# A graph attention kernel: 20 of its 782 tiles of edge rows gathered from x instead of from the table, 1/std applied in the centring, base sums moved into the first softmax

### Which function is being tuned?

```python
h = maximum(layernorm(x), 0)                    # no scale and no shift
h_src, h_dst, h_edge = h @ W_src.T, h @ W_dst.T, edge_attr @ W_edge.T     # 4 heads of 32
e_src, e_dst, e_edge = head sums of h_src*attn_src, h_dst*attn_dst, h_edge*attn_edge
a  = edge_softmax(leaky_relu(e_src[src]  + e_dst[dst]), dst)
a2 = edge_softmax(leaky_relu(e_edge      + e_dst[dst]), dst)
out = x + h_dst + segment_sum(a * h_src[src], dst) + segment_sum(a2 * h_edge, dst)
```

### Which lines change?

Twenty more tiles join the 49 of the nodes in the first phase: for each of the first 20 tiles of edges (all 16 of chunk 0 and 4 of chunk 1) GpSimd gathers the 128 rows of x by the source index at the start of the kernel, and they are normalised and projected as the nodes are, straight into the buffer of gathered rows. The number of indirect DMAs stays 782, 762 of them from the table. The division by the standard deviation moves from the copy of the projected rows into the centring, which VectorE and ScalarE now do for the nodes (GpSimd takes two of four for the gathered tiles), so two projected tiles are copied at once. The hidden rows (`ht`) now lie in the later buffers, so that chunk 0 can be projected at once. The base sums run inside the steps of chunk 0 as one addition for each quad, 4 quads within its softmax and 9 after it; their stores, and the load of the base rows, go with them. Part of the marks, and the order check, are done later (the check in the step of chunk 45). The loads of indices move ahead.

```diff
+RAW = 20
...
+        cells = node_tiles + RAW
+        bn = sb("bn", [P, cells, 6])
+        moments = sb("moments", [P, cells, 2])
+        spread = sb("spread", [P, 3, cells])
...
-        ht = he_memory[:, 0:node_tiles * P].rearrange("p (t f) -> p t f", f=P)
-
-        line = rows[:, BUFS - 1, :, :].rearrange("p t f -> p (t f)")[:, 0:tiles + 1].bitcast(I32)
-        line_steps = msg_memory[:, 4 * tiles:5 * tiles]
+        ht_homes = [m.rearrange("p t f -> p (t f)") for m in (he[:, 1, :, :], xe[:, BUFS - 1, :, :], he[:, BUFS - 1, :, :])]
+
+        def ht(t, n=1):
+
+            home, o = (t // TILES, t % TILES) if t < 3 * TILES else (2, t - 2 * TILES)
+            return ht_homes[home][:, o * P:(o + n) * P]
...
+        table_quads = len(quad)
+
+        def mine(who, b):
+
+            if b < table_quads:
+                shares = {"v": (0, 1), "a": (2, 3), "g": ()}
+            else:
+                shares = {"v": (0,), "a": (1,), "g": (2, 3)}
+            return [j for j in shares[who] if j < len(quads_all[b])]
+
+        def raw_rows(t):
+            c, k = divmod(t - node_tiles, TILES)
+            return rows[:, c, k, :]
+
+        def cell_in(t):
+            return xn[:, t, :] if t < node_tiles else raw_rows(t)[:, 0:P]
+
+        def cells_out(two):
+            n = len(two)
+            if two[0] < node_tiles:
+                return rows_out[:, two[0]:two[0] + n, :]
+            c, k = divmod(two[0] - node_tiles, TILES)
+            return rows[:, c, k:k + n, :]
+
+        def cell_ht(b, t):
+            return ht(t) if t < node_tiles else ht_raw[:, b % 2, t - quads_all[b][0], :]
+
+        def raw_tiles(c):
+
+            return max(0, min(TILES, RAW - c * TILES)) if isinstance(c, int) else 0
+
+        def fetched(c, i, q):
+
+            return 16 * (TILES * i + gathers(c) - raw_tiles(q))
...
+            for c in range(2):
+                if raw_tiles(c):
+                    load_idx(c, c)
...
-                if b == len(quad) - 4:
-                    load(0, 0, 0)
+            load(0, 0, 0)
+            for c in range(BUFS):
+                if not raw_tiles(c):
+                    load_idx(c, c)
...
+                if isinstance(c, int) and c == 1:
+                    store_base(fills[0])
+                    sp.wait_ge(S["b_proj"], 2 * TILES // QUAD)
+                    load_edges(2, 0, 2)
+                    for some in fills[1:]:
+                        store_base(some)
+                    return
+                if isinstance(c, int) and c == 2:
+                    sp.wait_ge(S["base_out"], 16 * (len(fills) + 1))
+                    for n in range(3):
+                        load_base(n, 0, n)
+                    sp.wait_ge(S["fill_out"], 16 * (len(fills) + 1))
+                else:
+                    hold(S["result_ready"], c - 2)
+                    load_base(c, i, q)
+                store_windows(c - 2)
...
-            def center(b):
-
-                g_.wait_ge(S["node_mv"], quad[b][-1] + 1)
-                wait(g_, S["n_turned"], b - 1)
-                for t in quad[b][2:]:
-                    last = g_.tensor_scalar(normal[:, b % 2, t % QUAD, :], xn[:, t, :], moments[:, t, 0:1], None,
-                                            ALU.subtract)
-                last.then_inc(S["normed_g"], 1)
-
-            for b, some in enumerate(quad):
-                if len(some) > 2:
-                    center(b)
+            def raw_gather(r):
+                c, k = divmod(r, TILES)
+                g_.indirect_dma_start(out=rows[:, c, k, 0:P], out_offset=None, in_=x[:, :],
+                                      in_offset=bass.IndirectOffsetOnAxis(ap=idx[:, c, k:k + 1], axis=0)
+                                      ).then_inc(raw_sem[r // QUAD], 16)
+
+            for c in range(2):
+                if raw_tiles(c):
+                    g_.wait_ge(idx_in[c], 16)
+                    g_.nop(nofuse=True)
+                    for k in range(raw_tiles(c)):
+                        raw_gather(c * TILES + k)
+
+            for b, some in enumerate(quads_all):
+                if mine("g", b):
+                    g_.wait_ge(S["shift_ready"], b + 1)
+                    wait(g_, S["n_turned"], b - 1)
+                    for j in mine("g", b):
+                        last = g_.tensor_scalar(normal[:, b % 2, j, :], cell_in(some[j]), moments[:, some[j], 0:1],
+                                                spread[:, 2, some[j]:some[j] + 1], ALU.subtract, ALU.mult)
+                    last.then_inc(S["normed_g"], 1)
             g_.wait_ge(S["table_out"], 16 * (len(quad) + 1))
 
             def step(c, i, q):
                 g_.wait_ge(idx_in[q], 16 * (i + 1))
-                if isinstance(c, int) and c == BUFS - 1:
-                    g_.wait_ge(S["unfit_ready"], 1)
                 wait(g_, S["msg_ready"], 2 * (c - BUFS + 1))
                 g_.nop(nofuse=True)
-                for t in range(gathers(c)):
+                for t in range(raw_tiles(c), gathers(c)):
...
+                if isinstance(c, int) and c == 1:
+                    pe.wait_ge(S["base_added"], len(quad))
...
+                if isinstance(c, int) and c == 0:
+                    node_base(early_base[0])
+                    node_base(early_base[1])
                 turn_logits(c)
                 sums_of(0, 4, 6)
                 gather_ends(c)
...
-                act.wait_ge(S["var_ready"], b + 1)
-                part = bass.ds(quad[b][0], len(quad[b]))
-                act.activation(spread[:, 1, part], spread[:, 0, part], ACT.Sqrt).then_inc(S["std_ready"], 1)
+                act.wait_ge(S["node_mv"], quads_all[b][-1] + 1)
+                if b == 0:
+                    act.wait_ge(S["eps_set"], 2)
+                part = bass.ds(quads_all[b][0], len(quads_all[b]))
+                act.activation(spread[:, 1, part], moments[:, part, 1], ACT.Sqrt, bias=eps[:, 0:1]
+                               ).then_inc(S["std_ready"], 1)
+
+            def node_center(b):
+                some = quads_all[b]
+                if not mine("a", b):
+                    return
+                act.wait_ge(S["shift_ready"], b + 1)
+                wait(act, S["n_turned"], b - 1)
+                for j in mine("a", b):
+                    last = act.activation(normal[:, b % 2, j, :], cell_in(some[j]), ACT.Identity,
+                                          bias=spread[:, 0, some[j]:some[j] + 1], scale=spread[:, 2, some[j]:some[j] + 1])
+                last.then_inc(S["normed_a"], 1)
...
-                act.wait_ge(S["inv_ready"], b + 1)
-                for t in quad[b]:
-                    k = t // 2
-                    if t % 2 == 0:
-                        act.wait_ge(S["n_proj"], k + 1)
-                    o = (t % 2) * 2 * P
-                    act.activation(rows_out[:, t, :], pair_ps[k % len(pair_ps)][:, o:o + NROW], ACT.Copy,
-                                   scale=spread[:, 2, t:t + 1]).then_inc(S["node_rows"], 1)
-
-            for b in range(len(quad)):
+                for n, two in enumerate(pairs_of[b]):
+                    k = pair_of[b] + n
+                    act.wait_ge(S["n_proj"], k + 1)
+                    both = pair_ps[k % len(pair_ps)][:, :].rearrange("p (j c) -> p j c", j=2)
+                    act.activation(cells_out(two), both[:, 0:len(two), 0:NROW], ACT.Copy
+                                   ).then_inc(S["node_rows"], len(two))
...
-                v.wait_ge(S["node_mv"], some[-1] + 1)
+
+            def node_center(b):
+                some = quads_all[b]
                 part = bass.ds(some[0], len(some))
-                v.tensor_scalar(spread[:, 0, part], moments[:, part, 1], EPS, None, ALU.add).then_inc(S["var_ready"], 1)
-                wait(v, S["n_turned"], b - 1)
-                for t in some[:2]:
-                    last = v.tensor_scalar(normal[:, b % 2, t % QUAD, :], xn[:, t, :], moments[:, t, 0:1], None,
-                                           ALU.subtract)
-                last.then_inc(S["normed_v"], 1)
-
-            def node_inv(b):
-                part = bass.ds(quad[b][0], len(quad[b]))
                 v.wait_ge(S["std_ready"], b + 1)
                 v.reciprocal(spread[:, 2, part], spread[:, 1, part]).then_inc(S["inv_ready"], 1)
+                v.wait_ge(S["inv_ready"], b + 1)
+                v.wait_ge(S["node_mv"], some[-1] + 1)
+                v.scalar_tensor_tensor(out=spread[:, 0, part], in0=moments[:, part, 0], scalar=-1.0, in1=spread[:, 2, part],
+                                       op0=ALU.mult, op1=ALU.mult).then_inc(S["shift_ready"], 1)
+                wait(v, S["n_turned"], b - 1)
+                for j in mine("v", b):
+                    last = v.tensor_scalar(normal[:, b % 2, j, :], cell_in(some[j]), moments[:, some[j], 0:1],
+                                           spread[:, 2, some[j]:some[j] + 1], ALU.subtract, ALU.mult)
+                last.then_inc(S["normed_v"], 1)
...
```

(170 more changed lines are left out.)

98 lines of the change are left out of this document (60 added, 38 removed).

### What did one profiled run look like?

One profiled execution on the slowest core, in us unless ns is written; L12 is line 12 of the kernel. 1 busy time (PEld: TensorE's weight loads), 2 busy tenths in 40 slices (PEclk: granted clock), 3 DMA queues, 4 the chain that ended last, 5 costly groups with the idle time before them and its releaser, 6 DMA issues.

```text
span 1047.1 us, 21530 instructions
## 1 busy us (share of the span) xinstructions
PE 896.9 (86%) x5548; PEld 747.5 (71%) x5548; DVE 790.5 (75%) x2141; ACT 333.8 (32%) x768; POOL 754.8 (72%) x814
## 2 busy tenths in 40 slices
PE   6669888888899889898889888979988989889896
PEld 6658777777677677677677777767767767767784
DVE  8767886776777777678677777777777867867675
ACT  6233332233233233233233323323323323332240
POOL 5477777777777777777777777777777777777760
PEclk9879999999999999999999999999999999999898
DMA  9696454454445445445445444444544544544420
GB/s 247 181 345 175 117 166 120 116 147 137 114 125 161 114 121 165 114 119 157 124 116 160 124 114 139 147 114 122 163 114 118 164 117 116 154 130 117 122 62 16
DMA packets 116171, 143.80 MB, mean 137 GB/s; under 512 B 39856, under 2 KB 97072, under 8 KB 109872
## 3 DMA queue, kind: packets, MB, share of 16 engines
q1 hardware_dynamic: 90688, 88.99, 26.7%
q0 software_dynamic: 25024, 54.50, 22.4%
q10 hardware_dynamic: 432, 0.00, 0.0%
HBM read 126.95 MB, written 16.46 MB: 137 GB/s over the span
## 4 chain that ended last, share of the span: by engine, by line
POOL 69%; issue 24%; ACT 2%; DMA 1%; DVE 1%; PE 1%; POOLq 1%; SPq 0%
POOL rows L435 69%; ACT hot_memory L677 1%; PE agg_ps L577 1%; DMA table<-hot_memory 1%; DMA xn<-x 0%; ACT he L666 0%; DMA rows<-table,idx 0%; ACT spread L652 0%; POOLq L235 0%; PE turn_ps L481 0%; PE proj_ps L493 0%; DVE bn L771 0%; POOLq L71 0%; POOL normal L419 0%; POOLq L227 0%
## 5 line engine op out<-in xcount | busy, mean ns | idle before, releaser
L435 POOL DMA_INDIRECT rows<-table,idx x782 | 738.7, 945 | 250.1 <-issue 238.0
L577 PE MATMUL agg_ps<-msg,hot_memory 128*128 128x264 f32 x1568 | 414.5, 404 | 0.3 <-DVE msg L988 0.3
L577 PEld LDWEIGHTS agg_ps<-msg,hot_memory 128*128 128x128 f32 x1568 | 292.3, 199 | 42.9 <-DVE msg L988 0.8
L531 PE MATMUL proj_ps<-w_edge_t,xe 128*128 128x132 f32 x1568 | 274.8, 312 | 0.0
L531 PEld LDWEIGHTS proj_ps<-w_edge_t,xe 128*128 128x128 f32 x1568 | 242.9, 193 | 13.0 <-ACT turned L691 0.2
L691 ACT ACTIVATE turned<-turn_ps 128x512 bf16<-128x512 f32 x196 | 117.0, 597 | 397.6 <-PE turn_ps L519 387.5
L698 ACT ACTIVATE he<-proj_ps 128x432 f32<-128x432 f32 (+1 forms) x294 | 139.0, 490 | 107.2 <-PE proj_ps L532 107.2
L532 PE MATMUL proj_ps<-window,turned 128*128 128x12 bf16 x784 | 134.5, 172 | 0.0
L519 PE MATMUL turn_ps<-ident,hot_memory 128*128 128x128 f32 x784 | 128.4, 288 | 2.2 <-DVE hot_memory L844 2.2
L919 DVE TENSOR_REDUCE scan_ps<-he 128x64 f32<-128x192 f32 x49 | 18.6, 380 | 147.5 <-DMA rows<-table,idx 138.4
L844 DVE TENSOR_TENSOR hot_memory<-wt_ps,rel 128x1024 f32<-128x1024 f32 x98 | 119.3, 1220 | 0.0
(11 more groups left out here) (110 smaller groups left out, 804.4 us busy)
## 6 DMA issues: line engine op xcount, KB each, us to landing
xe<-edge SPq DMA_DIRECT2D x49, 1024.0 KB, 5.0
rows<-table,idx POOLq DMA_INDIRECT x782
runs<-dst_runs SPq DMA_DIRECT2D x49, 192.0 KB
base_rows<-base SPq DMA_DIRECT2D x98, 64.0 KB
out<-result SPq DMA_DIRECT2D x98, 64.0 KB
table<-hot_memory SPq DMA_DIRECT2D x12, 272.0 KB, 3.9
xn<-x SPq DMA_DIRECT2D x6, 512.0 KB, 7.1
base<-xn SPq DMA_DIRECT2D x3, 1024.0 KB
```

Of the source, the lines that this page charges most:

```text
L435: g_.indirect_dma_start(out=rows[:, q, t, :], out_offset=None, in_=table[:, :], in_offset=bass.IndirectOffsetOnAxis(ap=idx[:, q, t:t + 1], ...
L531: pe.matmul(proj_ps[n % 2][:, o:o + ROW], xe[:, q, t, :], w_edge_t[:, :], start=True, stop=True)
L577: pe.matmul(agg_ps[s][:, 0:G * GC], hot[:, q, t, :], msg[:, t, :, :].rearrange("p g k -> p (g k)"), start=(t == s * HALF), stop=False)
```

### What were the times without the change?

| what | value |
|---|---|
| median of 3 runs | 1049.64 us (1049.2 to 1051.14) |
| the profiled execution | 1048.91 us, its span 1047.1 us |
| TensorE matmul busy | 896.9 us, 86% |
| VectorE busy | 790.5 us, 75% |
| ScalarE busy | 333.8 us, 32% |
| GpSimd busy | 754.8 us, 72% |
| chain that ended last | POOL 69%, issue 24%, ACT 2%, DMA 1%, DVE 1%, PE 1% |
| all DMA | 143.80 MB, mean 137 GB/s |

### What was expected?

The prediction took GpSimd's issue of gathers as the bound: 1049.6 us less 25 for 20 gathers, plus 3 for a later start and 6 of stall, gives 1033.6 us; predicted 1033 us, range 1026 to 1041 us.

### What happened to the run time?

The edit saved 1.1% of the run time.

The kernel after takes 1037.89 us (median of 4 runs, 1037.37 to 1038.35), the kernel before 1049.42 us beside it. The ratio is 0.9888, with a 95% interval of 0.9874 to 0.9901: 11.5 us, or 1.1%, faster. The forecast was 1033 us, with a range of 1026 to 1041 us.

The account below looks back on a forecast made before the run.

Parts of the forecast that it names:

- The bound and the 20 gathers: GpSimd's issue of 782 indirect DMAs bounds the kernel; 20 gathers leave that path at 1.25 us each, winning 25 us.
- The start, 3 us later: First table gather on GpSimd comes 3 us later, near 43 us, as the five gathered quads must be centred before it.
- ScalarE's slower pace for a quad: While the table is built, ScalarE needs 0.3 us more than 1.65 us a quad, some 4 us in 12 given back.
- the last table store: It took 6.6 us beside chunk 0's loads, which now come behind it, so 2 us of the start come back.
- The wait before the gathers of chunk 4, 6 us: GpSimd stalls 6 us: chunk 1's messages come near 104 us, chunk 4's gathers want to start at 98 us.
- the nine late base sums: Nine quads of base sums after chunk 0's messages, at the old 1.2 us a quad, delay chunk 1's messages.
- The pace of the gathers: Gathers on GpSimd were priced at 1.25 us each, as before the change, with no term for slower ones.

### Why the time came out inside the range, with two terms wrong

The main cause of the measured 11.5 us is the 20 gathers that left GpSimd's path. GpSimd issues 782 indirect DMAs one behind the other, 1.249 us each, and nothing else sets the end; 20 of them now run while the table is built, which is worth 25.0 us. With everything else of the change but no tile gathered from x, the kernel took 1054.5 us, 4.3 us more than the kernel before beside it. In that kernel alone the first table gather waited for its indices until 43.76 us, 5.5 us after the table had been stored; I estimate 1049 us without that wait, so the rest of the change is worth about 1 us. Against the 25.0 us stand 3.8 us of later start and 10.2 us in the 762 gathers that remain; the tail is 0.6 us shorter.

The prediction's sum was 25 us won, 3 us given back by a later start and 6 us by a wait: 1033.6 us.

**The bound and the 20 gathers: right.** The prediction read the path as GpSimd's chain of gathers and counted 25 us. From the first table gather to the last, the kernel after also shows only the 0.30 us gap between two of them.

**The start, 3 us later: right in size (3.8 us), and its parts differ.** The prediction had 4 us from ScalarE's slower pace for a quad, less 2 us from the last table store, and only a mention of the centring of the gathered quads. ScalarE's pace did go from 1.65 to 1.98 us a quad, as forecast. Its timeline in the kernel after, one square root for each quad:

```profile
26.34 0.37 ACT L749 ACTIVATE spread<-moments,eps 128x4 f32<-128x4 f32 x1
...
28.33 0.39 ACT L749 ACTIVATE spread<-moments,eps 128x4 f32<-128x4 f32 x1
...
30.31 0.40 ACT L749 ACTIVATE spread<-moments,eps 128x4 f32<-128x4 f32 x1
```

But with GpSimd's centring of ten gathered tiles given to VectorE and ScalarE, the first table gather waited for the table's store and started at 41.01 us, 0.7 us later than before the change. Both of the prediction's terms were too small, and nearly cancelled there: the last store of the table was issued at 38.5 us in place of 32.8, 5.7 us later and not 4, and the first table gather followed it after 2.5 us in place of 7.5, so 5 us came back and not 2. With no tile gathered from x that store was issued at 35.8 us; the last 2.7 of the 5.7 us thus come with the five gathered quads. The other 3.1 us are GpSimd's centring, which ended at 43.95 us in the kernel after; the first table gather followed 0.16 us later and waited for nothing else, so the table had been stored by then.

**The wait before the gathers of chunk 4, 6 us: this term was wrong; it was 0.** The prediction said that the nine late base sums, at 1.2 us a quad, would hold chunk 1's messages until 104 us while chunk 4's gathers wanted to start at 98 us. The messages were ready at 94.0 us and the gathers started, on their turn, at 101.48 us. Chunk 0's messages were ready at 69.6 us and not at 75: from the start of its softmax they took 15.0 us with four quads of base sums inside, and 15.4 us before without them, so those base sums added nothing. The nine quads took 7.6 us (71.1 to 78.7) and not 11: one addition over 512 columns takes 0.69 us, where before there were four additions for a quad and the pace was 1.19 us. The old pace was carried over to a new instruction. Chunk 1's messages then took 15.3 us more, where the prediction's figures leave 18.

**The pace of the gathers, taken as unchanged: wrong, and the larger miss.** A gather takes 955 ns after the change and took 944 ns before, all through the kernel, which is 8 us in 762. It is tied to one part of the change: with the ten gathered tiles centred by VectorE and ScalarE instead of GpSimd, a gather took 946 ns and the kernel 1026.65 us, 11.2 us less than the kernel after. In the traces, whose spans differ by 10.7 us, 8.1 us are the pace and 3.1 us the start, less 0.5 us of a longer tail. It isn't the place of the index tile (moved back: 955 ns, 1039.5 us; moved forward in the kernel before: 945 ns, 1049.7 us), nor the form of the centring (one operation: 955 ns; two in the kernel before: 945 ns), nor the number of instructions as far as it was tried (ten memsets in place of the centrings: 945 ns; 14 beside them: 955 ns). Nor is it centring on GpSimd as such: in the kernel before, GpSimd centres 24 tiles of nodes, and its gathers take 944 ns. Why every gather is slower with these ten instructions, those ahead of them as well (961 ns against 947 ns between 5 and 28 us), stays open: the waits on semaphores that come with them, what they read, and the tiles that VectorE and ScalarE take over when they are gone were not tried apart.

**One gather of 2.71 us: not foreseen, 1.8 us.** The change moves a part of the marks (`tile_keep`, on VectorE a comparison of 1.77 us and a scaling of 0.96 us) behind the start of the table gathers; before, they ran at 31.16 us, when GpSimd was idle. In the kernel after the gather that started at 47.96 us ended at 50.67 us, 0.12 us after VectorE's `tile_keep` scaling ended at 50.55 us. The same holds where no tile is gathered from x, at another time. VectorE's timeline there, beside a gather that started at 45.17 us and took 3.31 us, to 48.48 us:

```profile
45.01 1.77 DVE L943 TENSOR_TENSOR tile_keep<-msg 8x1568 f32<-8x1568 int32 x1
...
47.40 0.96 DVE L949 TENSOR_SCALAR tile_keep<-tile_keep 8x1568 f32<-8x1568 f32 x1
```

That scaling ended at 48.36 us, again 0.12 us ahead. In all eight kernels that have the change one gather took 2.47 to 3.36 us and ended 0.11 to 0.13 us after the scaling. No run took these instructions away alone, so this rests on the traces. They show that the scaling was not alone: at 0.94 us the gather that started at 45.17 us would have ended at 46.11 us, while the comparison still ran (to 46.78 us) and the scaling had not begun. The Trainium skill says in "SBUF — State Buffer", section "SBUF: two separate sides", that GpSimd can't write the descriptors of its DMAs while a VectorE instruction in a two-port mode holds the port pair that both share, and in the part "A bandwidth-pool intuition that's wrong" that such a DMA is blocked until some 115 ns after VectorE ends. The 0.12 us of these traces agree. By the same section of the Trainium skill, a VectorE instruction with two inputs in SBUF takes the pair only against a GpSimd instruction that reads SBUF. The comparison has two inputs in SBUF and the gather reads its indices there, so this can be how the comparison held it; no run here tried it.

The two wrong terms nearly cancelled: 6 us were forecast and did not come, and 10.2 us came that were not forecast. So the time, 1037.9 us, lies 5 us above the forecast, inside the range, and a hit on the range is no proof of the sum.

### What carries over to other kernels?

Where one engine issues a long run of equal instructions, price a change by how many there are and how long one takes; then read the mean of one before and after, since 11 ns in 762 instructions took back a third of what removing 20 had won. Price a reshaped operation by rows of its new shape and not by the pace of the old one. Try taking other work off the engine that is the bound, even ahead of its run: ten short centrings, given to engines with room, were worth 11.2 us here, of which 8.1 us came from the pace, whose cause is open. And look at what the other engines do beside the bound one: VectorE's marks cost nothing at 31 us, while GpSimd was idle, and 1.8 us beside its gathers.

### What did the runs show of the hardware that was not expected?

- An indirect DMA of 128 rows cost GpSimd 944 to 946 ns in seven kernels and 955 ns in four, with the same 0.305 us gap. The slow ones are all those in which GpSimd centres the gathered tiles; gathers that ran before these instructions were slow as well. The cause is open.
- A gather of 0.95 us took 2.47 to 3.36 us when it started during VectorE's comparison for `tile_keep`, in eight kernels, and ended 0.11 to 0.13 us after the scaling behind it.
